# Three products of a fused block in float32r from high and low parts, and one stage of the order moved

## The chip, the cores and the metric

One Trainium2 chip, one of its cores. The number is device time in microseconds (us) for one execution of the whole program on that core; a program's time is the median of its runs. Nothing else runs on the chip.

## The reference, cut to what matters

x is 8 sequences x 1024 positions x 256 channels, all float32. A block is: FFN, attention, the same FFN again.

```
def ffn(x):                      # W_r, W_k, W_v: 256x256
    x_prev = x shifted by one position
    xr = mu_r * x + (1 - mu_r) * x_prev
    xk = mu_k * x + (1 - mu_k) * x_prev
    r = sigmoid(xr @ W_r.T);  k = relu(xk @ W_k.T) ** 2
    return r * (k @ W_v.T)

x = x + 0.5 * ffn(layernorm(x))                    # FFN 1
h = layernorm(x)
q, k, v = h@Wq + bq, (h@Wk + bk)@Wc@We, (h@Wv + bv)@Wc@We
o = causal linear attention of q, k, v, 16 heads of 16, feature elu + 1
y = h + o @ Wo + bo                                # W: the output product
x = x + layernorm(y) * gamma + beta
x = x + 0.5 * ffn(layernorm(x))                    # FFN 2
```

## The kernel before, in words

The work is cut into 32 steps. A step k is a tile of 2 x 128 positions (128 positions of two sequences, side by side; p is 0 or 1 for the sequence) with all 256 channels, which are kept as CI = 2 blocks of 128. Steps 0 to 7 of the pipeline are written out in `fill`, then a hardware loop over two steps at a time (`run`, FIRST = 8, so 24 steps, 12 passes) runs `body`, then `drain` finishes. Each engine has its own fill, body and drain; engines meet only through semaphores, and every engine executes its list strictly in the order written. So the order is written out by hand, engine by engine, and a stage in `body` has a lag: `stage(ffn_V, 1, f1, gate_f2, -5)` in iteration k works on step k - 1. One iteration therefore holds work of FFN 1, attention and FFN 2 for different steps. The steps of an iteration are called stages here.

The stages of TensorE (PE) in an iteration, with the short names used below:

- **T f2, T f1, aT, oT**: transposes of 128x128, 4 each, of the normalised input of FFN 2, of FFN 1, of the attention, and of the attention's result (`ffn_T`, `attn_T`, `output_transpose`).
- **R, K, V** of FFN 1 (f1) and FFN 2 (f2), and **W**, the output product: 256x256x256 products, each 4 matmuls of 128x128 weights with 256 moving columns (`ffn_R`, `ffn_K`, `ffn_V`, `output_product`). In R, V and W the activations are the stationary operand and the weight matrix moves.
- **kT, kv, q, S, O, st, scores**: the rest of the attention.

All three transposes of FFN 1, FFN 2 and attention go through one PSUM bank, `bank_T`. T f1 may begin only when the mixes of FFN 2 have read what T f2 left there: its argument `mixed_f2` waits for `f2.s["xk"]` and `f2.s["xr"]`. What follows T f2 is: ScalarE (ACT) scales the shifted part into `f_w` (`previous_part`, 4 instructions, L860), then VectorE (DVE) makes `f_xk` and `f_xr` (`mix`, 2 + 2 instructions, L1181). What follows oT is `evacuate_output` on ACT (L913: `attnT` from PSUM `bank_B`), and then W on PE, which waits for `A["oT"]`. After V f1 DVE forms the gate (`gate`, L1191, writes `f_t`), after which GpSimd (POOL) adds the residual (`x1_sum`, L1592). After W DVE adds the residual of the attention (`attention_residual`, L1276, writes `y`).

POOL also makes the factors of the layer norms (`x_factors`, `x1_factors`, `x2_factors`, `y_factors`: chains of four or two tiny instructions), `h2_and_bo` (L1606), `x1_and_beta` (L1615), `x3_sum` (L1598) and `states` (L1625 to L1631).

Of the kernel before, what the change touches and what calls it, by code (L numbers as in the profile page):

```python
# [14 lines left out]
def macaron_program(nc, x, Wq, bq, Wk, bk, Wv, bv, Wc, We, Wo, bo, gamma, beta, W_r, W_k, W_v, mu_r, mu_k, out):  # L15
# [15 lines left out]
    B, S, D = x.shape  # L31
# [15 lines left out]
    with ctx:  # L47
        def sb(name, *shape):
            return ctx.enter_context(nc.sbuf_tensor(name, list(shape), F32))

# [54 lines left out]
        f1, f2 = ffn_buffers("f1"), ffn_buffers("f2")  # L105
        x_in = sb("x_in", P, NT, 2, D)
# [223 lines left out]
        def _(pe):  # L330
# [119 lines left out]
            def oT_out(k):  # L450
                evacuated(A["oT"], k)
# [44 lines left out]
            def ffn_V(k, q, f, left, d):

                pe.wait_ge(f.s["ka"], upto(k))
# [4 lines left out]
                for p in range(2):  # L503
                    last = products(psVlast[p] if is_last else psV[:, p, :],
# [111 lines left out]
            def output_product(k, q, left, d):  # L616
                pe.wait_ge(A["oT"], upto(k))
# [3 lines left out]
                for p in range(2):  # L621
                    last = products(psW[:, p, :], lambda ci: attnT[:, ci, p, :], lambda ci: wo_p[:, ci, :])
                last.then_inc(A["wp"], 1)

            def fill():
# [99 lines left out]
                ffn_V(6, 0, f1, gate_f2, -5)  # L725
                output_product(3, 1, O_out, 0)
# [93 lines left out]
        def _(act):  # L820
# [50 lines left out]

            def k_relu(k, q, f):
# [36 lines left out]
            def evacuate_output(k, q):  # L909
# [3 lines left out]
                activation(attnT[:], psOT, ACT.Copy).then_inc(A["oT"], 1)  # L913
# [7 lines left out]
            def fill():  # L921
# [38 lines left out]
                mask_v(2, 0)  # L960
                k_relu(4, 0, f1)
# [5 lines left out]
                exp_q(2, 0)  # L967
                normalise_x2(0, 0)
# [9 lines left out]
                exp_q(3, 1)  # L978
                evacuate_h2T(4, 0)
# [32 lines left out]
                exp_q(5, 1)  # L1012
                evacuate_h2T(6, 0)

            def body(stage):
# [7 lines left out]
                stage(mask_v, 2)  # L1023
                stage(previous_part, 5, f2, psT2)
# [6 lines left out]
                stage(normalise_x1, 1)  # L1031
                stage(evacuate_h2T, 1)
# [51 lines left out]
        def _(dve):  # L1084
# [186 lines left out]

            def attention_residual(k, q):
# [235 lines left out]
        def _(pool):  # L1508
# [78 lines left out]

            def x1_sum(k, q):
# [44 lines left out]
            def fill():  # L1633
# [25 lines left out]
                x1_and_beta(2, 0)  # L1659
                x_factors(6, 0)  # L1660
# [22 lines left out]
            def body(stage):  # L1683
                stage(y_factors, 5)
                stage(x_factors, 0)
# [3 lines left out]
                stage(states, 3)  # L1689
                stage(x1_sum, 1)  # L1690
# [55 lines left out]
```

## Time and profile before

| | us |
|---|---|
| time, median of 3 runs | 689.64 (689.17 to 690.23) |
| the profiled execution, its own time | 691.84 |
| its span in the profile | 690.1 |
| PE busy | 673.0 of the span (98%) |
| DVE, ACT, POOL busy | 497.6, 437.7, 374.8 |
| granted clock of TensorE, mean | 0.995 of full speed |

The profiled execution took 2.2 us longer than the median of the timed runs, and 1.7 us of its time lie outside the span. The profile counts a float32 matmul as two records of MATMUL and two of LDWEIGHTS: R of both FFNs is 64 stages of 4 matmuls and 512 records. A record's duration runs to its modelled end, so consecutive records overlap; how fast a stage goes is read from the difference of two starts.

### The profile page before, as it was taken

The page shows a single profiled execution, that of the slowest core. Times are in us where ns is not written, and L with a number is a line of the kernel's source. Part 1 is how long each engine was busy: PE and PEld are TensorE (multiplying, and loading weights), DVE is VectorE, ACT ScalarE, POOL GpSimd, SP SyncE. Part 2 cuts the span into 40 slices and gives each one's busy share as a digit, 9 for nine tenths or more (in the row PEclk, how much of TensorE's full clock was granted, in tenths as well). Part 3 has the DMA queues.
Part 4 walks back from the last instruction along what each step waited for, and adds up shares of the span by engine and source line. Part 5 has one row for each costly group of instructions (what it writes and reads, how often), then busy time and mean ns, then how long its engine had stood idle before and what let it go on. Part 6 is the DMA issues. An engine that isn't in the chain of part 4 may idle for free.

```text
span 690.1 us, 28746 instructions
## 1 busy us (share of the span) xinstructions
PE 673.0 (98%) x11139; PEld 588.3 (85%) x11139; DVE 497.6 (72%) x1458; ACT 437.7 (63%) x1121; POOL 374.8 (54%) x704
## 2 busy tenths in 40 slices
PE   8799999999999999999999999999999999999997
PEld 7688888887888888888888888888888888888875
DVE  4657766776777777777777777787777778777673
ACT  4566665765667666676767667676766767664633
POOL 4834544563555665555565556566555656644431
PEclk9999999999999999999999999999999999999999
DMA  6110001111110011111011111101111110101201
GB/s 174 58 19 10 11 10 40 20 29 36 40 38 18 24 36 36 38 38 38 9 33 36 36 38 38 38 8 35 36 36 38 38 32 13 35 19 25 58 2 46
DMA packets 64681, 23.56 MB, mean 34 GB/s; under 512 B 46592, under 2 KB 64640, under 8 KB 64640
## 3 DMA queue, kind: packets, MB, share of 16 engines
q1 hardware_dynamic: 63936, 22.83, 13.6%
q8 instruction: 28, 0.46, 0.3%
q10 hardware_dynamic: 704, 0.16, 0.1%
q14 instruction: 13, 0.11, 0.1%
HBM read 12.36 MB, written 10.62 MB: 33 GB/s over the span
## 4 chain that ended last, share of the span: by engine, by line
PE 93%; DVE 2%; POOL 1%; issue 1%; ACT 1%; DMA 1%; SPq 0%; DVEq 0%; POOLq 0%; ACTq 0%
PE bank_K L390 16%; PE bank_R L390 16%; PE bank_V L390 15%; PE bank_R L537 8%; PE bank_B L390 8%; PE bank_T L459 7%; PE bank_B L576 5%; PE bank_A L570 5%; PE bank_A L390 4%; PE bank_B L605 4%; PE bank_K L554 2%; PE bank_B L459 2%; DMA wr_raw<-in_L_ffn_W_r_dram 1%; PE bank_A L544 1%; ACT f_w L860 0%
## 5 line engine op out<-in xcount | busy, mean ns | idle before, releaser
L860 ACT ACTIVATE f_w<-bank_T,omuk 128x256 f32<-128x256 f32 x128 | 53.6, 470 | 121.9 <-PE bank_T L459 121.9
L390 PE MATMUL bank_K<-f_xk,wkT 128*128 128x256 f32 x512 | 122.7, 383 | 2.3 <-DVE f_xk L1181 2.3
L390 PE MATMUL bank_R<-wrT,f_xr 128*128 128x256 f32 x512 | 123.2, 384 | 0.7 <-DVE f_xr L1181 0.7
L390 PE MATMUL bank_V<-wvT,f_ka 128*128 128x256 f32 x508 | 120.6, 380 | 0.0
L1592 POOL TENSOR_TENSOR x<-x_in,f_t 128x512 f32<-128x512 f32 x32 | 40.7, 1272 | 137.6 <-DVE f_t L1191 137.6
L390 PEld LDWEIGHTS bank_K<-f_xk,wkT 128*128 128x128 f32 x512 | 93.4, 192 | 16.3 <-issue 3.1
L390 PEld LDWEIGHTS bank_R<-wrT,f_xr 128*128 128x128 f32 x512 | 95.8, 192 | 13.3 <-DVE f_xr L1181 0.9
L390 PEld LDWEIGHTS bank_V<-wvT,f_ka 128*128 128x128 f32 x508 | 92.0, 190 | 10.7 <-issue 0.4
L1181 DVE SCALAR_TENSOR_TENSOR f_xk<-bank_T,muk,f_w 128x256 f32<-128x256 f32 x128 | 55.9, 478 | 25.3 <-ACT f_w L860 23.9
L1191 DVE SCALAR_TENSOR_TENSOR f_t<-f_th,bank_V 128x512 f32<-128x512 f32 x63 | 43.0, 682 | 29.7 <-ACT f_th L887 13.3
L537 PE MATMUL bank_R<-h2T,wkvq 128*32 128x128 f32 x2048 | 62.5, 274 | 0.0
L390 PE MATMUL bank_B<-wo_p,attnT 128*128 128x256 f32 x256 | 61.0, 381 | 1.1 <-ACT attnT L913 0.9
L1598 POOL TENSOR_TENSOR x<-x,f_t 128x512 f32<-128x512 f32 x31 | 39.5, 1275 | 36.5 <-DVE f_t L1191 36.5
L537 PEld LDWEIGHTS bank_R<-h2T,wkvq 128*32 128x32 f32 x2048 | 54.0, 110 | 4.4 <-issue 1.2
L1181 DVE SCALAR_TENSOR_TENSOR f_xr<-bank_T,mur,f_w 128x256 f32<-128x256 f32 x128 | 55.4, 474 | 1.3 <-ACT f_w L860 1.3
L390 PEld LDWEIGHTS bank_B<-wo_p,attnT 128*128 128x128 f32 x256 | 48.2, 190 | 8.4 <-ACT attnT L913 1.9
L860 ACT ACTIVATE f_w<-bank_T,omur 128x256 f32<-128x256 f32 x128 | 53.6, 479 | 0.0
L1568 POOL TENSOR_TENSOR f_negm<-f_mv,neg_one 128x2 f32<-128x2 f32 x64 | 26.7, 417 | 47.4 <-DVE f_mv L1148 43.4
L874 ACT ACTIVATE f_relu<-bank_K 128x512 f32<-128x512 f32 x64 | 37.6, 588 | 21.5 <-PE bank_K L390 21.5
L1606 POOL TENSOR_TENSOR h2b<-h,bo_rep 128x512 f32<-128x512 f32 x32 | 40.7, 1272 | 12.4 <-DVE y L1276 10.8
L1562 POOL TENSOR_TENSOR f_rstd<-f_veps,neg_half 128x2 f32<-128x2 f32 x64 | 44.2, 690 | 5.0
L1276 DVE TENSOR_TENSOR y<-bank_B,h2b 128x512 f32<-128x512 f32 x32 | 22.1, 692 | 33.4 <-PE bank_B L390 33.4
(133 smaller groups left out, 1377.6 us busy)
## 6 DMA issues: line engine op xcount, KB each, us to landing
x_in<-in_L_attn_x_dram SPq DMA_DIRECT2D x32, 256.0 KB, 2.8
out_dram<-x SPq DMA_DIRECT2D x31, 256.0 KB, 2.1
v_scratch<-vaug SPq DMA_DIRECT2D x64, 34.0 KB
vbd<-v_scratch SPq DMA_DIRECT2D x128, 16.0 KB, 2.2
wk_raw<-in_L_ffn_W_k_dram SPq DMA_DIRECT2D x1, 256.0 KB, 3.7
wr_raw<-in_L_ffn_W_r_dram SPq DMA_DIRECT2D x1, 256.0 KB, 4.5
wv_raw<-in_L_ffn_W_v_dram SPq DMA_DIRECT2D x1, 256.0 KB, 4.8
wq_raw<-in_L_attn_Wq_dram SPq DMA_DIRECT2D x1, 256.0 KB, 3.1
```

Source lines behind the costliest of these rows:

```text
L390: last = mm(out_of, lhs_of(ci), rhs_of(ci), start=ci == 0, stop=ci == CI - 1)
L459: last = tr(ps[:, ci, p, :], src[:, p, ci * P:(ci + 1) * P], ident[:])
L537: last = mm(psQ[o:o + C, g, :], wkvq[:, ci, w:w + C], h2T[:, ci, p, :], start=ci == 0, stop=ci == CI - 1, skip_group_check=True, tile_posi ...
L570: last = mm(psA[j * C:(j + 1) * C, p, n], kbd[p * KV:(p + 1) * KV, n, j, :], qf[p * KV:(p + 1) * KV, q, :, n * C:(n + 1) * C], start=True, ...
L860: last = activation(f.w[:, i, ci, :, 1:], ps[:, ci], ACT.Identity, scale=omu[:, ci:ci + 1])
L874: activation(f.relu[:].rearrange("q c p t -> q (c p t)"), bank_K[:, :], ACT.Relu).then_inc(f.s["relu"], 1)
L1181: last = v.scalar_tensor_tensor(out=f.mixed[name][:, q, ci], in0=ps[:, ci], scalar=mu[:, ci:ci + 1], in1=f.w[:, i, ci, :, 0:P], op0=ALU.mu ...
L1191: v.scalar_tensor_tensor(out=f.t1[:], in0=f.th[:], scalar=1.0, in1=psV, op0=ALU.add, op1=ALU.mult).then_inc(f.s["t1"], 1)
L1562: g_.tensor_tensor(rstd[:], veps[:], neg_half[:], ALU.pow).then_inc(s[names[1]], 1)
L1592: g_.tensor_tensor(x1[:, q], x_in[:, k % NT], f1.t1[:], ALU.add).then_inc(f1.s["y"], 1)
L1598: g_.tensor_tensor(x3[:, q], x2[:, q], f2.t1[:], ALU.add).then_inc(f2.s["y"], 1)
L1606: g_.tensor_tensor(h2b[:, q], h2[:], bo_rep[:].unsqueeze(1).broadcast_to([P, 2, D]), ALU.add).then_inc(A["h2b"], 1)
```

## The change

Three stages of the iteration get another form: R and V of FFN 1 and W. Each operand is kept as two tiles of type float32r: the high part (a copy in float32r) and the low part (the operand less its high part). A product of 4 float32 matmuls becomes 12 float32r matmuls of the same 128x128 by 256 shape: high by high, high by low, low by high, for both blocks of channels and both p.

The weights are split once, in fill: 3 copies on ACT, 3 subtractions on POOL. The activations are split in every iteration: `high_part` on ACT for xr and for ka, `low_part` on POOL for xr and for ka, and for the attention's result the existing `evacuate_output` writes the high part itself, and `output_low` on DVE makes the low part from PSUM. PE waits for the low parts. The split holds for R of steps 7 to 31, V of 7 to 30, W of 3 to 27, which is what the loop does, and one R and one W at the end of fill. K of both FFNs, R and V of FFN 2 stay as they are.

In PE's body T f1 moves from behind W to ahead of it.

```diff
+        f1.split = {"xr": sb_split("f1_xr_s", CI, 2, P), "ka": sb_split("f1_ka_s", CI, 2, P)}
+        f1.split_steps = {"xr": (7, 31), "ka": (7, 30)}
+        attnT_s = sb_split("attnT_s", CI, 2, P)
+        OUT_SPLIT = (3, 27)
...
+            def split_products(out_of, lhs_of, rhs_of):
+
+                terms = [(hl, hr, ci) for hl, hr in ((0, 0), (0, 1), (1, 0)) for ci in range(CI)]
+                for n, (hl, hr, ci) in enumerate(terms):
+                    last = mm(out_of, lhs_of(hl, ci), rhs_of(hr, ci), start=n == 0, stop=n == len(terms) - 1)
+                return last
+            def operand_ready(f, name, k):
+
+                if name in f.split and is_split(k, f.split_steps[name]):
+                    pe.wait_ge(f.low[name], since(f.split_steps[name], k))
...
             def ffn_R(k, q, f, left, d):
-                pe.wait_ge(f.s["xr"], upto(k))
+                operand_ready(f, "xr", k)
...
             def output_product(k, q, left, d):
-                pe.wait_ge(A["oT"], upto(k))
+                if is_split(k, OUT_SPLIT):
+                    pe.wait_ge(output_low_done, since(OUT_SPLIT, k))
...
# PE, body
                 stage(ffn_V, 1, f1, gate_f2, -5)
+                stage(ffn_T, 0, f1, psT1, mixed_f2, -5)
                 stage(output_product, 4, O_out, 0)
-                stage(ffn_T, 0, f1, psT1, mixed_f2, -5)
...
# ACT
+            def high_part(k, q, f, name, product):
+
+                act.wait_ge(f.s[name], upto(k))
+                if has(k - 1):
+                    act.wait_ge(f.s[product], upto(k - 1))
+                activation(f.split[name][:, 0], f.full[name][:, q], ACT.Copy).then_inc(f.high[name], 1)
...
                 stage(mask_v, 2)
+                stage(high_part, 1, f1, "ka", "vp")
                 stage(previous_part, 5, f2, psT2)
...
                 stage(normalise_x1, 1)
+                stage(high_part, 0, f1, "xr", "rp")
                 stage(evacuate_h2T, 1)
...
# DVE
+            def output_low(k, q):
+
+                dve.wait_ge(A["oT"], upto(k))
+                v.tensor_tensor(attnT_s[:, 1], psOT, attnT_s[:, 0].bitcast(F32),
+                                ALU.subtract).then_inc(output_low_done, 1)
...
                 stage(mix, 6, f2, psT2, "xr", 1, mur, "rp")
+                stage(output_low, 5)
                 stage(gate, 2, f1)
...
# POOL
+            def low_part(k, q, f, name):
+
+                pool.wait_ge(f.high[name], since(f.split_steps[name], k))
+                g_.tensor_tensor(f.split[name][:, 1], f.full[name][:, q], f.split[name][:, 0].bitcast(F32),
+                                 ALU.subtract).then_inc(f.low[name], 1)
...
                 stage(y_factors, 5)
+                stage(low_part, 1, f1, "xr")
                 stage(x_factors, 0)
...
                 stage(states, 3)
+                stage(low_part, 1, f1, "ka")
                 stage(x1_sum, 1)
```

Where the change moves instructions, first on PE, at the end of one iteration and the start of the next: T f2, R f1, oT, V f1, W, T f1, K f2 before (the first `bank_T<-ident,f_h` is T f2, the second T f1):

```order
L459 MATMUL bank_T<-ident,f_h 128x128 x4
L390 MATMUL bank_R<-wrT,f_xr 128x256 x4
L459 MATMUL bank_B<-ident,attn 128x128 x4
L390 MATMUL bank_V<-wvT,f_ka 128x256 x4
L390 MATMUL bank_B<-wo_p,attnT 128x256 x4
L468 REGISTER_ALU
L459 MATMUL bank_T<-ident,f_h 128x128 x4
L390 MATMUL bank_K<-f_xk,wkT 128x256 x4
```

and now:

```order
L507 MATMUL bank_T<-ident,f_h 128x128 x4
L424 MATMUL bank_R<-wr_s,f_xr_s 128x256 x12
L507 MATMUL bank_B<-ident,attn 128x128 x4
L424 MATMUL bank_V<-wv_s,f_ka_s 128x256 x12
L516 REGISTER_ALU
L507 MATMUL bank_T<-ident,f_h 128x128 x4
L424 MATMUL bank_B<-wo_s,attnT_s 128x256 x12
L417 MATMUL bank_K<-f_xk,wkT 128x256 x4
```

T f1 stands directly behind V f1, with R, oT and V between T f2 and it, where it had R, oT, V and W. Second, on DVE, the instructions from the mixes of FFN 2 to the residual of the attention, before:

```order
L1256 TENSOR_TENSOR am<-bank_A,causal 128x1024
L1181 SCALAR_TENSOR_TENSOR f_xk<-bank_T,muk,f_w 128x256 x2
L1181 SCALAR_TENSOR_TENSOR f_xr<-bank_T,mur,f_w 128x256 x2
L1191 SCALAR_TENSOR_TENSOR f_t<-f_th,bank_V 128x512
L1276 TENSOR_TENSOR y<-bank_B,h2b 128x512
```

and now:

```order
L1340 TENSOR_TENSOR am<-bank_A,causal 128x1024
L1265 SCALAR_TENSOR_TENSOR f_xk<-bank_T,muk,f_w 128x256 x2
L1265 SCALAR_TENSOR_TENSOR f_xr<-bank_T,mur,f_w 128x256 x2
L1359 TENSOR_TENSOR attnT_s<-bank_B,attnT_s 128x512
L1275 SCALAR_TENSOR_TENSOR f_t<-f_th,bank_V 128x512
L1366 TENSOR_TENSOR y<-bank_B,h2b 128x512
```

`output_low` stands behind all four mixes of FFN 2 and ahead of the gate of FFN 1.

## Rows read from the trace of the kernel before

**Rows 1.** Busy us (records) of PE, PEld, DVE, ACT, POOL in one iteration; clock; DMA.

```profile
300.12:320.32 20.20, 20.20 (x347) 17.93 (x346) 15.34 (x46) 13.58 (x35) 11.63 (x22) 1.00 0.14 33
```

**Rows 2.** PE in time order, one iteration: start us, us, engine, instructions.

```profile
299.92 0.66 PE L459 MATMUL bank_T<-ident,f_h 128*128 128x128 f32 x4
300.41 1.89 PE L390 MATMUL bank_R<-wrT,f_xr 128*128 128x256 f32 x8
302.14 0.60 PE L459 MATMUL bank_B<-ident,attn 128*128 128x128 f32 x4
302.58 1.89 PE L390 MATMUL bank_V<-wvT,f_ka 128*128 128x256 f32 x8
304.31 1.89 PE L390 MATMUL bank_B<-wo_p,attnT 128*128 128x256 f32 x8
306.03 0.60 PE L459 MATMUL bank_T<-ident,f_h 128*128 128x128 f32 x4
306.47 1.89 PE L390 MATMUL bank_K<-f_xk,wkT 128*128 128x256 f32 x8
...
311.76 0.60 PE L459 MATMUL bank_T<-ident,h 128*128 128x128 f32 x4
```

**Rows 3.** The same view: T f2 at the loop's first and last iteration.

```profile
134.32 0.66 PE L459 MATMUL bank_T<-ident,f_h 128*128 128x128 f32 x4
...
623.06 0.66 PE L459 MATMUL bank_T<-ident,f_h 128*128 128x128 f32 x4
```

**Rows 4.** Groups by form: us busy, mean ns of one record.

```profile
L336 PE MATMUL bank_R<-ident 128*128 128x128 f32 x18 | 2.2, 275 | 0.0
...
L390 PEld LDWEIGHTS bank_R<-wrT,f_xr 128*128 128x128 f32 x512 | 95.8, 192 | 13.3 <-DVE f_xr L1181 0.9 <-issue 0.2
...
L459 PEld LDWEIGHTS bank_B<-ident,attn 128*128 128x128 f32 x128 | 16.0, 142 | 3.3 <-DVE attn L1269 0.3 <-issue 0.2
```

**Rows 5.** ACT in time order, the same iteration.

```profile
300.61 0.84 ACT L860 ACTIVATE f_w<-bank_T,omuk 128x256 f32<-128x256 f32 x2 [2.23 <-PE bank_T L459]
301.34 0.84 ACT L860 ACTIVATE f_w<-bank_T,omur 128x256 f32<-128x256 f32 x2
302.31 0.21 ACT L863 ACTIVATE f_carry<-f_w 128x8 f32 x1
302.78 0.60 ACT L913 ACTIVATE attnT<-bank_B 128x512 f32<-128x512 f32 x1 [0.25 <-PE bank_B L459]
...
309.85 1.09 ACT L831 ACTIVATE h<-x,a_nmr,a_rstd 128x256 f32<-128x256 f32 x2
312.40 0.60 ACT L870 ACTIVATE h2T<-bank_T 128x512 f32<-128x512 f32 x1 [1.46 <-PE bank_T L459]
```

**Rows 6.** DVE in time order, the same iteration.

```profile
302.21 0.88 DVE L1181 SCALAR_TENSOR_TENSOR f_xk<-bank_T,muk,f_w 128x256 f32<-128x256 f32 x2 [0.51 <-ACT f_w L860]
303.01 0.86 DVE L1181 SCALAR_TENSOR_TENSOR f_xr<-bank_T,mur,f_w 128x256 f32<-128x256 f32 x2
304.57 0.69 DVE L1191 SCALAR_TENSOR_TENSOR f_t<-f_th,bank_V 128x512 f32<-128x512 f32 x1 [0.70 <-ACT f_th L887]
306.31 0.69 DVE L1276 TENSOR_TENSOR y<-bank_B,h2b 128x512 f32<-128x512 f32 x1 [1.05 <-PE bank_B L390]
```

**Rows 7.** POOL in time order: around the new places of its two stages.

```profile
300.35 0.40 POOL L1631 TENSOR_TENSOR st_carry<-sp,st 128x68 f32 x1
305.57 1.27 POOL L1592 TENSOR_TENSOR x<-x_in,f_t 128x512 f32<-128x512 f32 x1 [4.81 <-DVE f_t L1191]
...
318.37 1.28 POOL L1598 TENSOR_TENSOR x<-x,f_t 128x512 f32<-128x512 f32 x1 [0.57 <-DVE f_t L1191]
```

**Rows 8.** In fill: `attnT`, the W that waited for it, and the next stage.

```profile
72.16 0.58 ACT L913 ACTIVATE attnT<-bank_B 128x512 f32<-128x512 f32 x1
...
72.79 1.99 PE L390 MATMUL bank_B<-wo_p,attnT 128*128 128x256 f32 x8 [0.95 <-ACT attnT L913]
74.62 0.60 PE L459 MATMUL bank_T<-ident,f_h 128*128 128x128 f32 x4
```

More of the change, by code:

```diff
@@ L6 @@
 F32 = mybir.dt.float32
+F32R = mybir.dt.float32r
 ALU = mybir.AluOpType
@@ L233, in upto, with is_split, since @@
             return min(k, LAST) + 1 if isinstance(k, int) else k + 1
+        def is_split(k, steps):
+            return not isinstance(k, int) or steps[0] <= k <= steps[1]
+        def since(steps, k):
+            return k - steps[0] + 1
         block = ctx.enter_context(nc.Block())
@@ L450, in oT_out @@
             def oT_out(k):
-                evacuated(A["oT"], k)
+                if has(k) and is_split(k, OUT_SPLIT):
+                    pe.wait_ge(output_low_done, since(OUT_SPLIT, k))
+                else:
+                    evacuated(A["oT"], k)
             def W_out(k):
@@ L492, in ffn_R @@
                 for p in range(2):
+                    if "xr" in f.split and is_split(k, f.split_steps["xr"]):
+                        last = split_products(psR[:, p, :], lambda h, ci: f.split["xr"][:, h, ci, p, :],
+                                              lambda h, ci: wr_s[:, h, ci, :])
+                        continue
                     last = products(psR[:, p, :], lambda ci: f.xr[:, q, ci, p, :], lambda ci: wrT[:, ci, :])
@@ L503, in ffn_V @@
                 for p in range(2):
+                    if "ka" in f.split and is_split(k, f.split_steps["ka"]):
+                        last = split_products(psV[:, p, :], lambda h, ci: f.split["ka"][:, h, ci, p, :],
+                                              lambda h, ci: wv_s[:, h, ci, :])
+                        if p == 1:
+                            last.then_inc(f.s["vp"], 1)
+                        continue
                     last = products(psVlast[p] if is_last else psV[:, p, :],
@@ L616, in output_product @@
             def output_product(k, q, left, d):
[L617 removed]
+                if is_split(k, OUT_SPLIT):
+                    pe.wait_ge(output_low_done, since(OUT_SPLIT, k))
+                else:
+                    pe.wait_ge(A["oT"], upto(k))
                 left(k + d)
@@ L621, in output_product @@
                 for p in range(2):
+                    if is_split(k, OUT_SPLIT):
+                        last = split_products(psW[:, p, :], lambda h, ci: attnT_s[:, h, ci, p, :],
+                                              lambda h, ci: wo_s[:, h, ci, :])
+                        continue
                     last = products(psW[:, p, :], lambda ci: attnT[:, ci, p, :], lambda ci: wo_p[:, ci, :])
@@ L912, in evacuate_output @@
                     act.wait_ge(A["wp"], upto(k - 1))
-                activation(attnT[:], psOT, ACT.Copy).then_inc(A["oT"], 1)
+                activation(attnT_s[:, 0] if is_split(k, OUT_SPLIT) else attnT[:], psOT, ACT.Copy).then_inc(A["oT"], 1)
             def mask_v(k, q):
@@ L1434, in drain @@
                 mix(26, 0, f2, psT2, "xk", 0, muk, "kp")
+                output_low(27, 1)
                 gate(30, 0, f1)
@@ L1695, in drain @@
                 y_factors(27, 1)
+                low_part(31, 1, f1, "xr")
                 x1_and_beta(29, 1)
```

33 lines of the change are left out of this document (32 added, 1 removed).

## The prediction

> **What bounds the kernel now.** I read the windows of one iteration first, then the order in time of each engine in it. In the window TensorE (PE) is busy 20.20 of 20.20 us at full clock (1.00, the higher level, 2.4 GHz), with DVE at 15.34, ACT at 13.58 and POOL at 11.63 [rows 1]. The list of PE in time shows no gap in the iteration: each stage starts where the one before lets it [rows 2]. From the first T f2 of the loop to the last, 134.32 to 623.06, are 488.74 us [rows 3]: 24 iterations of 20.20 (484.8) and 3.9 us lost once. So only what happens between two T f2 counts, 24 times over. Busy PE is not yet all: a shorter stage pays only if the next one is not waiting for another engine. So I ask for each stage what it waits for, and how close that is.
>
> **The price of a matmul.** R f1 to oT, V to W and W to T f1 are 1.73, 1.73 and 1.72 us from start to start [rows 2], for 8 records each: 0.216 a record of 256 columns. At 2.4 GHz 256 columns take 0.107 us, so a record streams its columns twice and a float32 matmul four times; with 128 columns both the load and the stream are shorter, and the idle products come at 2.2/18 = 0.122 us [rows 4]. Loads of weights are hidden in it: one lasts 192 ns [rows 4], and if load and stream stood in line, 0.216 would have to hold both, and the 128-column record would be about 0.16, not 0.122.
>
> No float32r matmul is in the trace. Its floor is one stream of 256 columns, 0.107. Its ceilings: as slow as a float32 record, 0.216, or as a whole float32 matmul, 0.43. I take 0.110: half a float32 record is 0.108, and a transpose, whose load of 128 columns lasts 142 ns where the float32 one lasts 192 [rows 4], so about one stream of 128 columns (0.053) less, goes at 0.44/4 = 0.110 [rows 2], which shows that such loads can follow each other that fast. A stage is then 12 x 0.110 = 1.32 us in place of 1.73, 0.41 less; three of them 1.23 per iteration, 24 x 1.23 = 29.5 us in all, if PE never waits.
>
> The Trainium skill, FP8 and Floating Point Precision, TensorE Precision Notes, has true FP32 as four passes through the array and the array as natively about FP22, and the trace agrees on the four (4 x 0.107 = 0.43 a matmul); it does not state the speed of float32r, and by its reading of one pass the sum above stands. Against the change speaks the Trainium skill, TensorE: Matmul & The Clock Gate, What overlaps and what doesn't: a load overlaps running matmuls only when the row group differs. By that rule a load would stand in line with each of the 12 streams. The trace speaks against it, since 0.122 us is too short for both at 128 columns; as a mechanism of this kernel, with 0.053 us of load ahead of 0.107 of stream, it is the lower end of rival B below, 714.
>
> **Does PE wait? The walk.** Times t are from the start of T f2 (299.92). Now R f1 starts at 0.49, oT 2.22, V f1 2.66, W 4.39, T f1 6.11, K f2 6.55 [rows 2]. Everything behind K f2 is unchanged on PE, so the question is where K f2 starts.
>
> With 1.32 per stage: R f1 0.49, oT 1.81, V f1 2.25, done at 3.57. Next stands T f1, and it needs `bank_T` free: both mixes of FFN 2. Those hang on T f2, not on what PE does in between: ACT starts `f_w` at 0.69 and ends at 301.34 + 0.84, t = 2.26 [rows 5]; DVE mixes from 2.29 to 303.01 + 0.86, t = 3.95 [rows 6]. Before, T f1 came at 6.11 and had 2.2 us in hand; now it would come at 3.57 and waits until 3.95. A start after a wait comes 0.05 us behind the releaser (72.16 + 0.58 = 72.74, W at 72.79), and the stage then takes 1.83 where the others take 1.73, 0.10 more [rows 8]. T f1: 4.00.
>
> Then W. It needs `output_low`, which stands on DVE behind the four mixes. ACT has the high part of oT early: `f_carry` ends at t = 2.60, oT (from 1.81) is then in PSUM, so 0.60 us from about 2.6 gives 3.2 [rows 5]. DVE goes on at about 3.9 (its next instruction starts some 0.07 before the last one's end, as 303.01 against 302.21 + 0.88 [rows 6]) for 0.69 us, the price of `y`, which also reads 128x512 from PSUM [rows 6]: 4.58. W: 4.63, where T f1 (4.00 + 0.44 + 0.10 = 4.54) would have let it start. K f2: 4.63 + 1.32 + 0.10 = **6.05 instead of 6.55: 0.50 us an iteration, not 1.23.** The missing 0.73 is PE waiting for the chain T f2, `f_w`, mixes, `output_low`. Were T f1 still behind W, K f2 would come at 4.63 + 1.42 + 0.44 = 6.49, so moving it is worth nearly all of the 0.50: T f1 fills the wait for `output_low`.
>
> **The added work and what hides it.**
> - `low_part` of ka on POOL: 1.27 us (a 128x512 subtraction priced as the additions) behind `states`, which ends at t = 300.35 + 0.40 = 0.83, with 4.81 us idle behind it [rows 7]. Done at about 2.1, and V f1 is due at 2.25. That is a tie; if it comes late, V has until 2.6 before T f1 (4.00) feels it, since 2.6 + 1.32 is 3.9. Its high part on ACT falls in the 2.23 us idle ahead of `f_w` [rows 5].
> - `low_part` of xr: 1.27 on POOL ahead of `x_factors`. It delays the factors of the next layer norms by up to 0.4; `x3_sum` behind them has 0.57 idle ahead of it [rows 7], which takes it up. R f1 needs it 7 us later. Its high part on ACT, 0.6, falls in the 1.46 idle ahead of `h2T` [rows 5].
> - `output_low` delays the gate of FFN 1, which now has 0.70 idle ahead of it [rows 6]: it starts at about 4.5 as before (304.57 is 4.65), so `x1_sum` is not late. `y` follows W: at 306.31 - 304.31 = 2.00 behind its start, less 0.41, plus 0.10, so t = 6.32, as before (6.39).
> - What is closest next is aT: it needs `h` from ACT, now ended at 309.85 + 1.09 = 310.94, t = 11.02, a chain from `y` over POOL that moves with `y` to 10.95. aT comes at 311.76, t = 11.84, now 11.34. 0.4 in hand, some 0.2 of it for the load that goes ahead. No wait.
> - Engine sums: DVE 15.34 + 0.69 = 16.0, ACT 13.58 + 1.2 = 14.8, POOL 11.63 + 2.54 = 14.2, all under 19.7 [rows 1].
> - Fill: three weight splits lie beside waits of ACT and POOL; W(3) there gains 0.41 and waits about as much for its `output_low` behind the mixes. I take +0.3 in all, between 0 and 1.5. Drain is unchanged.
>
> **Sum.** 24 x 0.50 = 12.0 less, 0.3 more: the profiled execution's 691.84 becomes 680.1; the median stands 2.2 below it, so **678**.
>
> **Rivals.**
> - A, no waiting: the full 29.5 us, about 660. For it: nothing in the chain is longer than now, and if DVE's part were done by 3.6 both waits would be gone. Against it: four ends read from rows put the mixes at 3.95, whatever PE does.
> - B, the load of float32r weights does not hide, or a record streams twice as a float32 one does: 0.16 to 0.216 a record. Stages of 1.92 to 2.59; T f1 and W then wait for nothing, K f2 at 0.49 + 0.44 + 0.44 + 0.44 + 3 stages = 7.57 to 9.58, so 1.0 to 3.0 us more per iteration: 714 to 762. It decides from 0.152 us a record on: there 4.63 + 12 x 0.152 + 0.10 is 6.55. For it: no row of such a matmul, and three times as many loads as matmuls now. Against: the 0.110 of the transposes.
> - C, the waits grow: `low_part` of ka over 0.4 late, or the delayed factors or `h` in turn make aT or T f2 wait. 0.5 more per iteration brings it to no change, 690; half of that to 684.
> - D, the load rate binds a little: 0.122 to 0.135 a record (the float32 load at 128 columns, and four loads in 0.54). R and V only eat their own wait (V ends at 4.17 at most), W pays 12 x 0.012 to 0.025: K f2 at 6.2 to 6.35, 8 to 5 us gained, 682 to 685. It is the upper end of the forecast rather than another case.
>
> **How the numbers follow.** Forecast with D 0.62 (its own range 675 to 685), A and what lies between it and the forecast 0.11, C 0.12, B 0.15. 0.2% is 1.4 us, about what a measurement of this kernel tells from no change. Faster: forecast, A and half of C or a little more, 0.79; same: some of C, 0.05; slower: B and the rest of C, 0.16. The range leaves out the far part of A and B: 667 to 687.
>
> **What would show it.** T f2 to T f2 19.7 us; R f1 to oT 1.32; V f1 to T f1 1.75, T f1 released by `f_xr` of FFN 2; T f1 to W 0.63, W released by `attnT_s` from DVE; K f2 to the next T f2 13.65 as before. It is wrong if the float32r stage is not 1.3 us, if the four mixes end earlier than 3.95 behind T f2, or if a wait shows at V f1 or aT.

## The result, and the profile after

| | before | changed |
|---|---|---|
| median of 7 runs each | 689.17 us | 684.23 us |
| range of them | 688.45 to 690.23 | 683.59 to 686.43 |
| profiled execution, its own time | 691.84 | 684.23 |
| its span | 690.1 | 682.2 |

The ratio is 0.9936, interval 0.992 to 0.9951: faster, by 4.9 us (0.6%), where 11.6 were forecast. The time lies in the range, inside the case of D; the gain is less than half of the forecast's.

One iteration and the next, by the view of windows (columns as in [rows 1], which has 20.20 us):

```profile
316.67:336.56 19.89, 19.54 (x361) 17.78 (x357) 16.37 (x47) 14.81 (x37) 14.29 (x24) 1.00 0.14 33
336.56:356.36 19.80, 19.55 (x363) 17.80 (x358) 16.09 (x47) 14.70 (x37) 14.14 (x24) 1.00 0.15 33
```

A mean of 19.845 us, 0.355 less. PE is no longer busy throughout: 19.54 of 19.89, and the rest is one wait. PE in time order, against [rows 2]:

```profile
316.67 0.65 PE L507 MATMUL bank_T<-ident,f_h 128*128 128x128 f32 x4
317.08 1.68 PE L424 MATMUL bank_R<-wr_s,f_xr_s 128*128 128x256 f32 x12
318.59 0.60 PE L507 MATMUL bank_B<-ident,attn 128*128 128x128 f32 x4
318.95 1.67 PE L424 MATMUL bank_V<-wv_s,f_ka_s 128*128 128x256 f32 x12
320.96 0.65 PE L507 MATMUL bank_T<-ident,f_h 128*128 128x128 f32 x4 [0.35 <-DVE f_xr L1265]
321.37 1.70 PE L424 MATMUL bank_B<-wo_s,attnT_s 128*128 128x256 f32 x12
322.91 1.89 PE L417 MATMUL bank_K<-f_xk,wkT 128*128 128x256 f32 x8
...
336.56 0.66 PE L507 MATMUL bank_T<-ident,f_h 128*128 128x128 f32 x4
```

R f1 with oT behind it takes 318.95 - 317.08 = 1.87 us where [rows 2] have 2.17: 0.30 less, 0.41 forecast; R f1 to oT by itself is 1.51, where the forecast had 1.32. T f1 waits for the mix of FFN 2, as foretold. With t counted from the start of T f2, K f2 comes at t = 6.24 (6.14 in the other iteration), not at 6.55. What T f1 and W wait for, on ACT and DVE, against [rows 5, 6], and the two low parts on POOL, against [rows 7]:

```profile
317.36 0.84 ACT L926 ACTIVATE f_w<-bank_T,omuk 128x256 f32<-128x256 f32 x2 [1.34 <-PE bank_T L507]
318.09 0.84 ACT L926 ACTIVATE f_w<-bank_T,omur 128x256 f32<-128x256 f32 x2
...
319.23 0.60 ACT L991 ACTIVATE attnT_s<-bank_B 128x512 fp32r<-128x512 f32 x1
```
```profile
319.06 0.88 DVE L1265 SCALAR_TENSOR_TENSOR f_xk<-bank_T,muk,f_w 128x256 f32<-128x256 f32 x2 [0.62 <-ACT f_w L926]
319.86 0.86 DVE L1265 SCALAR_TENSOR_TENSOR f_xr<-bank_T,mur,f_w 128x256 f32<-128x256 f32 x2
320.64 0.68 DVE L1359 TENSOR_TENSOR attnT_s<-bank_B,attnT_s 128x512 fp32r<-128x512 f32 x1
...
323.18 0.69 DVE L1366 TENSOR_TENSOR y<-bank_B,h2b 128x512 f32<-128x512 f32 x1 [1.26 <-PE bank_B L424]
```
```profile
317.46 1.30 POOL L1688 TENSOR_TENSOR f_ka_s<-f_ka,f_ka_s 128x512 fp32r<-128x512 f32 x1
...
328.74 1.26 POOL L1688 TENSOR_TENSOR f_xr_s<-f_xr,f_xr_s 128x512 fp32r<-128x512 f32 x1
```

The chain keeps its length: `f_w` ends at t = 2.26, the mixes at 4.05 (3.96 in the other iteration), `output_low` at 4.65 (4.55). Then the loop's two ends, against [rows 3], with each wait and stop of PE above half a microsecond between them, and behind them the one stop for which no row names a releaser:

```profile
134.13 0.66 PE L507 MATMUL bank_T<-ident,f_h 128*128 128x128 f32 x4
...
137.26 1.69 PE L424 MATMUL bank_V<-wv_s,f_ka_s 128*128 128x256 f32 x12 [0.61 <-POOL f_ka_s L1688]
...
155.42 0.67 PE L628 MATMUL bank_A<-qf,kbd 64*32 64x128 f32 x32 [1.47 <-issue]
177.39 0.45 PE L628 MATMUL bank_A<-qf,kbd 64*32 64x128 f32 x15 [1.55 <-issue]
614.32 0.66 PE L507 MATMUL bank_T<-ident,f_h 128*128 128x128 f32 x4
643.41 0.43 PE L663 MATMUL bank_B<-st,qf 64*32 64x68 f32 x22 [0.86 <-issue]
```

614.32 - 134.13 = 480.19: 24 x 19.845 = 476.3, and 3.9 lost once. The stops of 1.47, 1.55 and 0.86 us stand inside a stage, where no row names a releaser. V f1 waits for the low part of ka once, in the loop's first iteration; in the steady ones it does not. (Behind the loop both kernels have four more waits, of 0.63 to 0.93 us, for DVE and ACT.) Before has one stop inside a stage in its loop, of 1.83 us, and R f1 behind it is slow; the last row is the window of that R f1, with the columns of [rows 1]:

```profile
156.45 0.45 PE L570 MATMUL bank_A<-qf,kbd 64*32 64x128 f32 x15 [1.83 <-issue]
...
157.36 3.54 PE L390 MATMUL bank_R<-wrT,f_xr 128*128 128x256 f32 x8
```
```profile
157.30:160.70 3.40, 3.40 (x10) 2.65 (x9) 2.32 (x5) 1.78 (x5) 0.00 (x0) 0.50 0.40 93
```

The granted clock is 0.50 there, the lower level (1.2 GHz), right behind the stop: oT starts at 160.74, so R f1 takes 3.38 us and not 1.73. So the 3.9 us that [rows 3] lose once are the stop, 1.83, and 1.65 of clock, and only 0.4 beside them.

### The profile page after: what moved, and what is told of

Same layout as the page of the kernel before. It is cut to its first block, busy times and chain, and to the rows that moved or that the text cites. A ratio compares the mean times of both kernels' runs of the same rounds, so it can differ in the third digit from the quotient of the medians.

```text
span 682.2 us, 29552 instructions
## 1 busy us (share of the span) xinstructions
PE 654.6 (96%) x11435; PEld 582.3 (85%) x11435; DVE 520.4 (76%) x1483; ACT 467.7 (69%) x1173; POOL 438.8 (64%) x756
## 4 chain that ended last, share of the span: by engine, by line
PE 85%; issue 4%; ACT 4%; DVE 3%; POOL 2%; DMA 1%; SPq 0%; DVEq 0%; POOLq 0%; ACTq 0%
PE bank_K L417 16%; PE bank_R L417 10%; PE bank_V L417 9%; PE bank_R L595 9%; PE bank_T L507 7%; PE bank_B L424 5%; PE bank_B L634 5%; PE bank_A L628 5%; PE bank_A L417 4%; PE bank_B L663 4%; ACT f_w L926 3%; PE bank_V L424 3%; PE bank_R L424 3%; PE bank_K L612 2%; PE bank_B L417 2%
## 5 line engine op out<-in xcount | busy, mean ns | idle before, releaser
L417 PE MATMUL bank_V<-wvT,f_ka 128*128 128x256 f32 x316 | 75.1, 380 | 0.0
L417 PE MATMUL bank_R<-wrT,f_xr 128*128 128x256 f32 x312 | 74.2, 381 | 0.7 <-DVE f_xr L1265 0.7
L417 PEld LDWEIGHTS bank_R<-wrT,f_xr 128*128 128x128 f32 x312 | 58.7, 190 | 9.2 <-DVE f_xr L1265 1.1
L417 PEld LDWEIGHTS bank_V<-wvT,f_ka 128*128 128x128 f32 x316 | 57.4, 190 | 7.0 <-issue 0.4
L897 ACT ACTIVATE f_h<-x,f_nmr,f_rstd 128x256 f32<-128x256 f32 x64 | 35.1, 596 | 22.9 <-POOL f_nmr L1663 22.7
L1275 DVE SCALAR_TENSOR_TENSOR f_t<-f_th,bank_V 128x512 f32<-128x512 f32 x63 | 42.8, 679 | 10.3 <-issue 6.0
L507 PE MATMUL bank_T<-ident,f_h 128*128 128x128 f32 x256 | 41.9, 287 | 8.7 <-DVE f_xr L1265 6.4
L897 ACT ACTIVATE h<-x,a_nmr,a_rstd 128x256 f32<-128x256 f32 x64 | 34.9, 592 | 21.5 <-POOL a_nmr L1663 18.2
```

What stands on the lines that cost most here:

```text
L417: last = mm(out_of, lhs_of(ci), rhs_of(ci), start=ci == 0, stop=ci == CI - 1)
L507: last = tr(ps[:, ci, p, :], src[:, p, ci * P:(ci + 1) * P], ident[:])
L897: last = activation(dst[:, p, :], src[:, p, :], ACT.Identity, bias=nmr[:, p:p + 1], scale=rstd[:, p:p + 1])
L1275: v.scalar_tensor_tensor(out=f.t1[:], in0=f.th[:], scalar=1.0, in1=psV, op0=ALU.add, op1=ALU.mult).then_inc(f.s["t1"], 1)
```

## The experiments

All ratios are to the kernel before. "Iteration" is the mean distance from T f2 to T f2 in the middle of the loop; the last column has the stops of PE with no releaser where the first two iterations end, near 156 and 178 us (in e3 the second stands at T f2, in e12 in R f1).

| run | median us | ratio, interval | iteration us | stops, us |
|---|---|---|---|---|
| e1_copy | 688.94 | 1.0004, 0.999 to 1.0017 | 20.20 | 0.96 |
| e8_move_only | 689.73 | 1.0008, 0.9995 to 1.0022 | 20.20 | 1.56 |
| e9_changed_again | 684.21 | 0.9922, 0.9899 to 0.9944 | 19.84 | 2.01, 1.83 |
| e2_t_behind | 694.68 | 1.0092, 1.0073 to 1.0111 | 20.29 | 1.20, 1.23 |
| e3_w_only | 684.74 | 0.9953, 0.9933 to 0.9974 | 19.90 | 1.31, 1.55 |
| e10_r_float32 | 684.70 | 0.9937, 0.9908 to 0.9966 | 19.84 | 1.88, 1.73 |
| e4_t2_ahead | 677.48 | 0.984, 0.9816 to 0.9865 | 19.62 | 0.65, 0.39 |
| e6_t2_w_only | 691.83 | 1.0056, 1.004 to 1.0071 | 20.21 | 0.80 |
| e7_t2_first | 676.75 | 0.983, 0.9809 to 0.985 | 19.59 | 0.86, 0.36 |
| e11_t2_kf | 684.89 | 0.9926, 0.9898 to 0.9955 | 19.88 | 0.72, 0.36 |
| e12_t1_twice | 701.48 | 1.0172, 1.0135 to 1.021 | 20.63 | 1.86, 0.54 |

**e1_copy: the kernel before, unchanged.**

> The kernel before, unchanged, once more. It tells how far a profiled execution and the median of the timed runs of one and the same program lie apart: in the first profile of it 2.7 us (691.84 against 689.17), with one stretch of 3.4 us at half the clock around R f1 at 157.4 us, where R takes 3.4 us to the next stage instead of 1.73. Theory 1 (that stretch is an accident of the one execution): the new profile shows the loop at 20.20 us an iteration, and without such a stretch its time is within 0.8 us of the median; with one, again about 2 us above it. Theory 2 (the profiler always costs this kernel 2 us, the changed one nothing): 2 to 3 us above the median again, with no such stretch. Ratio to the kernel before 1.000 +- 0.002.

Its profiled execution took 689.25 us, its median is 688.94. So an execution under the profiler does not stand 2.2 us above the median. The execution shown of before was a long one, by 2.6 us, and its trace says why: its stop is 1.83 us and not 0.96, and the half clock behind it costs 1.65, where the copy's clock is 1.00 through the whole loop. The copy's loop takes 486.30 us (134.15 to 620.45), 1.5 beyond 24 x 20.20, where [rows 3] have 3.9 beyond. The timed executions go the same way. Of the 73 executions of before with a clock on record, the 7 with a mean granted clock of 1.000 have a median of 687.2 us, the 25 with 0.995 one of 690.2, and the one with 0.990 took 692.4; those with 0.997 and 0.998 lie between, at 688.4 and 689.6.

**e2_t_behind: the changed kernel with T f1 behind W.**

```diff
-                stage(ffn_T, 0, f1, psT1, mixed_f2, -5)
                 stage(output_product, 4, O_out, 0)
+                stage(ffn_T, 0, f1, psT1, mixed_f2, -5)
```

> The changed kernel with T f1 put back behind W, all three float32r products kept. Theory 1 (W is held by the chain T f2, f_w, mixes, output_low, which ends 4.65 us behind T f2 whatever PE does): PE waits some 0.9 us ahead of W (V f1 ends at 3.82, W starts at 4.70), T f1 starts at 6.2, K f2 at 6.7 instead of 6.2 in the changed kernel and 6.55 before; an iteration of 20.2 to 20.35 us, so 690 to 693 us, no gain at all from the three products. Theory 2 (the gain comes from the cheaper products, 0.2 us each, and the wait for the mixes at T f1 is the only one): K f2 at 0.41 + 1.51 + 0.36 + 1.54 + 1.54 + 0.41 = 5.8, an iteration of 19.45, about 675 us.

```profile
318.18 0.66 PE L507 MATMUL bank_T<-ident,f_h 128*128 128x128 f32 x4
...
320.45 1.67 PE L424 MATMUL bank_V<-wv_s,f_ka_s 128*128 128x256 f32 x12
322.88 1.69 PE L424 MATMUL bank_B<-wo_s,attnT_s 128*128 128x256 f32 x12 [0.76 <-DVE attnT_s L1359]
324.42 0.60 PE L507 MATMUL bank_T<-ident,f_h 128*128 128x128 f32 x4
324.85 1.89 PE L417 MATMUL bank_K<-f_xk,wkT 128*128 128x256 f32 x8
```

W starts at t = 4.70, where it starts in the changed kernel too, T f1 costs its 0.43 behind it, and K f2 stands at 6.67. Three float32r products without the move lose time. W hangs on the chain, not on PE's own work.

**e8_move_only: before with T f1 ahead of W, all in float32.** The edit is the opposite swap, in the kernel before.

> The kernel before with T f1 ahead of W and nothing else. Theory 1 (the move only fills a wait that the cheaper products open): T f1 is due at 4.39, the mixes end at 3.95, no wait, an iteration stays at 20.20 and the time at 689. Theory 2 (the move itself gains, because T f1's chain starts earlier): below 20.1. Slower would mean that something behind T f1 or W (y, aT) has less in hand than I think.

Nothing changes: the move is worth 24 x (20.29 - 19.845) = 10.7 us with the three products, and nothing by itself.

**e3_w_only and e10_r_float32: R and V of FFN 1, or R alone, as before.** In e3 neither has high and low parts, in e10 R has none; the order stays the changed one. The edit of e10, cut:

```diff
-        f1.split = {"xr": sb_split("f1_xr_s", CI, 2, P), "ka": sb_split("f1_ka_s", CI, 2, P)}
+        f1.split = {"ka": sb_split("f1_ka_s", CI, 2, P)}
...
-                high_weight(wr_s, wrT, w_ready, 2)
...
-                stage(high_part, 0, f1, "xr", "rp")
...
-                stage(low_part, 1, f1, "xr")
```

> The changed kernel with R and V of FFN 1 in float32 again (their splits on ACT and POOL gone too); W in float32r, T f1 ahead of it. Theory 1 (the chain sets the end of this part): R and V at 1.73 end at 4.39, just behind the mixes (4.05), so T f1 no longer waits and starts at 4.4, W at 4.83, K f2 at 6.35; an iteration of 20.0 us, 0.15 us more than the changed kernel although two products give back 0.22 us each; about 687 us. Theory 2 (the added work of ACT and POOL is what costs): without their 2.5 us on POOL and 1.2 us on ACT the iteration gets shorter than the changed kernel's 19.85. Theory 3 (each product is worth its 0.2 us): 19.85 + 0.44 = 20.3, 694 us.

> The changed kernel with R of FFN 1 alone back in float32, its splits on ACT and POOL gone. Theory 1 (R's saving of 0.30 us falls into the wait for the mixes at T f1): R 1.73, so V f1 ends at 4.1 behind T f2, just where f_xr lets T f1 go (4.05 and some 0.15 more); an iteration of 19.80 to 19.90 us, the same as the changed kernel, 684 us. The subtraction x<-z on DVE, 0.75 us a piece in the changed kernel and 0.48 before, is 0.48 again without the low part of xr on POOL beside it. Theory 2 (every product is worth its price): 20.15 us, 691.

In the trace of e3:

```profile
319.37 1.89 PE L417 MATMUL bank_V<-wvT,f_ka 128*128 128x256 f32 x8
321.10 0.60 PE L507 MATMUL bank_T<-ident,f_h 128*128 128x128 f32 x4
321.45 1.68 PE L424 MATMUL bank_B<-wo_s,attnT_s 128*128 128x256 f32 x12
322.97 1.89 PE L417 MATMUL bank_K<-f_xk,wkT 128*128 128x256 f32 x8
```

With W alone in float32r PE waits for nothing in the loop and the iteration is 19.90, 0.30 less than before: one stage's saving, in full. R and V together add 0.055 of the 0.60 that they cost less; PE hands the rest back at T f1. Taking R back alone changes nothing that can be told.

**e4_t2_ahead and e6_t2_w_only: start the chain earlier.** T f2 goes ahead of the scores on PE, and the mixes of FFN 2, `output_low` and the gate of FFN 1 ahead of `causal_mask` on DVE (one lag less each, the ends of fill and drain to match). In e6 R and V are float32 besides.

```diff
-                stage(scores, 2)
                 stage(ffn_T, 4, f2, psT2, h2T_out, 3)
+                stage(scores, 2)
...
+                stage(mix, 5, f2, psT2, "xk", 0, muk, "kp")
+                stage(mix, 5, f2, psT2, "xr", 1, mur, "rp")
+                stage(output_low, 4)
+                stage(gate, 1, f1)
                 stage(causal_mask, 3)
...
-                stage(mix, 6, f2, psT2, "xk", 0, muk, "kp")
-                stage(mix, 6, f2, psT2, "xr", 1, mur, "rp")
-                stage(output_low, 5)
-                stage(gate, 2, f1)
```

> The changed kernel with the chain started earlier: on PE T f2 ahead of the scores (1.2 us earlier, relative to R f1), on DVE the mixes of FFN 2, output_low and the gate ahead of the causal mask. No product is changed. Theory 1 (PE waits only because the chain starts at T f2): both waits are gone, W starts at 4.2 behind where T f2 stood, an iteration is 13.65 + 0.41 + 1.51 + 0.36 + 1.54 + 0.44 + 1.54 = 19.45 us, about 674 to 675 us, and PE is busy without a gap in the iteration. It could fall short by 0.1 to 0.2 us if the low part of ka on POOL, which ends 0.1 us ahead of V f1, comes late. Theory 2 (another engine's sum, DVE or POOL, is the bound now): the waits move elsewhere, 19.85 stays.

> The order of the run with T f2 ahead of the scores, but R and V of FFN 1 in float32 again, W in float32r. With the waits gone every product should be worth its price. Theory 1: an iteration of 19.62 + 2 x 0.22 = 20.06 us, 9 to 10 us more than with all three products (677.5), about 687; in the changed kernel's own order the same two products were worth 0.05. Theory 2 (R and V in float32r are worth nothing in any order, because the added work of ACT and POOL takes it back): 19.6 to 19.7.

In the trace of e4:

```profile
313.03 0.87 PE L663 MATMUL bank_B<-st,qf 64*32 64x68 f32 x64
313.83 0.66 PE L507 MATMUL bank_T<-ident,f_h 128*128 128x128 f32 x4
314.42 1.16 PE L628 MATMUL bank_A<-qf,kbd 64*32 64x128 f32 x64
315.50 1.70 PE L424 MATMUL bank_R<-wr_s,f_xr_s 128*128 128x256 f32 x12
317.04 0.60 PE L507 MATMUL bank_B<-ident,attn 128*128 128x128 f32 x4
317.40 1.67 PE L424 MATMUL bank_V<-wv_s,f_ka_s 128*128 128x256 f32 x12
318.91 0.60 PE L507 MATMUL bank_T<-ident,f_h 128*128 128x128 f32 x4
319.26 1.68 PE L424 MATMUL bank_B<-wo_s,attnT_s 128*128 128x256 f32 x12
320.78 1.89 PE L417 MATMUL bank_K<-f_xk,wkT 128*128 128x256 f32 x8
```

No row has a wait, and the window of an iteration has PE busy 19.63 of 19.63. Both kernels without waits differ by 20.21 - 19.62 = 0.59, so R and V are worth 0.30 each as soon as PE need not wait: this shows that the chain, and not the price of the products, had eaten them. The new order has a price: the scores used to overlap the end of `attend_states` (st), and with T f2 between them they don't. So 20.20 - 3 x 0.29 + about 0.29 is 19.62, and e6, with one product, is back at 20.21. e6 is yet 3.0 us slower by its median than before beside it (688.79), and its profiled execution is 1.9 us longer than the copy's. Counted from R f1, since T f2 stands elsewhere, these 1.9 are 0.7 in the fill (135.36 against 134.64), 0.6 in the loop (to 622.24 against 620.95) and 0.6 in the drain (67.2 us against 66.6 to the end). e4 beats both kernels, by 11 and about 7 us.

**e7_t2_first and e11_t2_kf: T f2 ahead of st too, to get the overlap back.** In e11 `k_feature` (kf) goes behind `causal_mask` on DVE besides.

```diff
-                stage(attend_states, 3)
                 stage(ffn_T, 4, f2, psT2, h2T_out, 3)
+                stage(attend_states, 3)
```
```diff
-                stage(k_feature, 2)
...
                 stage(causal_mask, 3)
+                stage(k_feature, 2)
```

> All three products in float32r, T f2 one more stage earlier, ahead of the product with the states (st), so that st and the scores stand side by side again. In the run with T f2 between them st to R f1 took 2.47 us, T f2 in it, against 2.19 in the changed kernel, so the transposes cost 0.28 more there. Theory 1 (two neighbouring stages that use half of the rows overlap, and T f2 broke that): an iteration of 19.35 us, 671 us. T f2 then comes at 11.9 behind K f2, and its input from ACT is ready at 11.9: if it is late, PE waits up to 0.15 there. Theory 2 (the switch to and from 128x128 transposes costs the same at any place): 19.6, 677.

> All three products in float32r, T f2 ahead of the product with the states, and on DVE the key feature kf behind the causal mask instead of ahead of the mixes. In the run without this last step kf took 1.19 us instead of 0.28 while POOL made the low part of ka, and held the mixes back to 3.1 us behind the end of f_w's first half. Theory 1 (kf is held by POOL's use of SBUF, and T f1's wait there was its effect): the mixes start at f_w's end, T f1 does not wait, an iteration of 19.50 us, 674 us. Theory 2 (whatever DVE does beside the low part is slowed): the mixes take 0.9 us longer instead, 19.6 as now.

From the first of T f2, st and scores to R f1 are 314.90 - 312.58 = 2.32 us in e7, where e4 has 2.47: half of the overlap is back. But the iteration is 19.59, not the 19.35 of theory 1. kf, now beside the low part of ka on POOL, takes 1187 ns instead of 303, and the mixes stand behind it:

```profile
L1318 DVE SCALAR_TENSOR_TENSOR kf<-yk,ek 128x128 f32<-128x128 f32 x18 | 21.4, 1187 | 0.0
```

The same group of e4, in the same stretch (240 to 600 us):

```profile
L1318 DVE SCALAR_TENSOR_TENSOR kf<-yk,ek 128x128 f32<-128x128 f32 x18 | 5.5, 303 | 0.0
```

How much of the iteration the late mixes cost is not shown: in the iterations of e7 in the middle of the loop PE has no wait above 0.1 us. In e11, where theory 1 had 19.50, kf meets `x1_sum` of POOL instead and takes 671 ns, `y` comes later, and in every second iteration PE waits 0.34 us at T f2 for `f_h`, the end of the chain that rival C spoke of. Neither theory of e11 had that; its iteration is 19.88. e7 has the lowest median, 676.75, but its interval and that of e4 overlap: between these two nothing is shown.

**e5_probe: 84 products that nothing reads, ahead of the first work.** 24 float32r matmuls of 128 stationary columns and 512 moving, 24 with 256 moving, 24 with 64 stationary and 256 moving, 12 float32 (24 records) of 256.

> The changed kernel with 84 products that nothing uses ahead of its work, in four rows: 24 in float32r with 128 stationary and 512 moving columns, 24 with 128 and 256, 24 with 64 and 256, and 12 in float32 with 128 and 256 (24 records). They tell what a float32r matmul's 0.126 us is made of. Theory 1 (the load of 128 columns comes at most every 0.12 us, and the stream of 256 takes 0.107): 0.216 a record at 512 columns (stream), 0.12 to 0.126 at 256, 0.107 to 0.11 at 256 with half the stationary columns, 0.216 a record in float32. Theory 2 (float32r streams 256 columns in 0.126, a sixth slower than one pass): about 0.25 at 512, 0.126 with 64 stationary columns as well. The time is some 10 us longer than the changed kernel's and says nothing.

```profile
5.04 6.99 PE L367 MATMUL bank_R<-probe_m,probe_w 128*128 128x512 f32 x24
11.86 3.03 PE L367 MATMUL bank_V<-probe_m,probe_w 128*128 128x256 f32 x24
14.73 2.89 PE L367 MATMUL bank_A<-probe_m,probe_w 128*64 128x256 f32 x24
17.46 5.34 PE L367 MATMUL bank_B<-probe_f,ident 128*128 128x256 f32 x24
22.64 0.60 PE L390 MATMUL bank_K<-ident,wk_raw 128*128 128x128 f32 x4
```

From start to start and per record: 2.87/24 = 0.120 us for a float32r record of 256 columns, 0.114 with half the stationary columns, 5.18/24 = 0.216 for float32. The median of this kernel says nothing, since the work is added. The row with 512 columns has two paces: its first records come 0.43 us apart, though the view of windows has the granted clock at 1.00 there, and the 17 from 8.00 to 11.86 us 3.86/17 = 0.227 apart. That second pace tells what the 0.120 is made of, and neither theory had it: 256 columns more cost 0.107, one stream, so each record pays about 0.013 beside its stream, and with half the stationary columns about 0.007 (0.114 less 0.107). What a record pays beside its stream thus goes with the stationary columns, and it is added to the stream even where that takes 0.213.

The probe has a second finding, on the stops. It is the changed kernel, and its loop starts 17 us later (151.56). That loop has one stop in its first two iterations, of 1.27 us, and loses 1.3 us beyond 24 x 19.84, where the changed kernel loses 3.9.

**e12_t1_twice: before, with the four transposes of T f1 in the loop issued twice.**

```diff
                 pe.wait_ge(f.s["h"], upto(k))
+                if f is f1 and not isinstance(k, int):
+                    for p in range(2):
+                        for ci in range(CI):
+                            tr(ps[:, ci, p, :], f.h[:, p, ci * P:(ci + 1) * P], ident[:])
                 transposes(ps, f.h, f.s["hTp"])
```

> The kernel before with the four transposes of T f1 in the loop issued twice, so that one iteration has as many matmul and load records more as the float32r W adds (four of each), without any new operand, wait or other engine's work. Priced by the transposes of before, 0.44 us an iteration, 24 of them 10.6 us: about 699.5. In the profiles so far the kernels of the old order (before, its copy, the move alone) have one stop above 0.5 us inside the scores of the first two iterations of the loop, 0.96 to 1.83 us, and those with float32r products and the changed order have two, 1.2 to 2.0 us each. If a longer program is enough for the second stop, it shows here too, near 178 us, and the loop from the first T f2 to the last is 24 x 20.64 plus about 3, the median about 701. If the second stop belongs to the float32r products or to what feeds them, there is one stop here, and the median is about 699.5. Were a repeated transpose hidden in a wait of PE, which no row suggests, the iteration would stay 20.20.

The iteration rises by 0.43, 10.3 us in 24; the median rises by 12.2. A second stop is there, of 0.54 us at 179.01, in R f1 and not in the scores, and the loop loses 3.1 us beyond its steady pace, where the copy lost 1.5. So a second stop can come without float32r, a third as long as the changed kernel's. It is one profile, and what sets the length stays open.

**e9_changed_again: the changed kernel, unchanged.**

> The changed kernel, unchanged, once more. In its first profile the first two passes of the loop have stops of 1.47 and 1.55 us inside the scores, between two of their 64 records, where no stage begins, and the third and later passes none; the copy of the kernel before had 0.96 us there in all, its first profile 1.83. Theory 1 (the stops belong to the loading of the loop's instructions and vary from execution to execution): the loop again at 19.79 and 19.90 us in turn, stops of 1 to 4 us in all at its start. Theory 2 (they belong to the changed program): 3.0 us again. Ratio to the kernel before 0.992 to 0.995.

The ratio repeats. Its profiled execution, 687.62, is 3.4 above its median and has both stops again, longer, with the same steady iterations, 19.89 and 19.80. Behind each of the two the granted clock is 0.50 for 3.4 us (157.75 to 161.16 and 181.64 to 185.05), which the first profile of the changed kernel has nowhere in its loop. e10 has one such stretch, from 155.0 to 158.4. The stops of 1.83 (before and e9), 1.88 and 2.01 us have one behind them, the 1.86 of e12 and those of 1.73 and less do not; what decides it is not shown.

## Why the prediction was wrong in size and right in its mechanism

**Right.**
- The chain T f2, `f_w`, mixes, `output_low` holds PE, not PE's own work, and T f1 and W are released by the two instructions named. Starting that chain earlier (e4) pays what the products save; e2 leaves W where the chain puts it.
- The move was said to be worth nearly all of the gain. It is worth more: without it (e2) the iteration is 0.09 longer than before, with it 0.355 shorter.
- K f2 to the next T f2 is 336.56 - 322.91 = 13.65, as before. In the steady iterations V f1 and aT have no wait; the low part of ka ends at t = 2.09, the tie of 2.1 against V at 2.28. In the loop's first iteration the tie is lost: V f1 waits 0.61, and K f2 comes at 6.54.
- A load of float32r weights hides. The Trainium skill, TensorE: Matmul & The Clock Gate, What overlaps and what doesn't, lets a load overlap only with another row group; here every load covers the full rows, and by that rule a record would take at least the 0.16 us of rival B; measured are 0.120, and 0.122 before, so the trace contradicts it.

**The step that failed first: the price of a record.** "I take 0.110", from the transposes, whose load lasts 142 ns. The load of the float32r weights lasts as long as the float32 one, and so does the load of the idle products of before, which the prediction took for shorter:

```profile
L424 PEld LDWEIGHTS bank_R<-wr_s,f_xr_s 128*128 128x128 f32 x300 | 37.4, 191 | 0.0
```
```profile
L336 PEld LDWEIGHTS bank_R<-ident 128*128 128x128 f32 x18 | 2.2, 192 | 0.1
```

With oT's 0.43 taken off, the stage is 12 x 0.120 = 1.44 us, not 1.32: the nearest row was the one of 0.122 [rows 4], that of D, with a load of 192 ns, and not the transposes'. e5 measured it by itself. At W, the only stage that does not wait for its own saving, it costs 0.12 an iteration, 2.9 us of the 12.0. The start of W, 4.655 on the mean for 4.63, costs 0.6; T f1 starts 0.24 behind the mixes and not 0.05, but then has only 0.41 to W, so that this hardly counts. What is left is 24 x 0.355 = 8.5.

**The second failed term, put at nothing: what is lost once.** Copy and changed kernel, profiled execution against profiled execution (each within 0.3 us of its median): 8.5 from the iterations, less 3.9 - 1.5 = 2.4 at the loop's start, less 0.83 in the drain (67.88 us from the last T f2 to the end, 67.05 in the copy; 0.86 is the stop inside st), less 0.3 outside the span, is 5.0; 689.25 - 684.23 = 5.0. Of the 2.4, 1.55 are the second stop, 0.5 the first, which is longer (1.47 for 0.96), and 0.3 the wait of V f1. "Drain is unchanged" was wrong, and the loop's start was not looked at, though [rows 3] showed 3.9 us lost once. The fill, for which 0.3 were added, costs nothing: the first T f2 stands at 134.13, the copy's at 134.15. The medians bear out a loss beside the iterations: 24 iterations give 8.6 us in e9 and e10 and 7.2 in e3, and the medians lie 6.0, 5.5 and 3.8 below those of before measured beside them.

The three profiles of kernels in float32 with the iteration of before (before, e1, e8) have one stop there. The five with float32r products and T f2 in its old place have two, 1.20 to 2.01 each (the table and the rows above), but the probe, whose loop is the changed kernel's and starts later, has one. The four with T f2 moved have 0.36 to 0.86, and e12 has a second without float32r. So the second stop came with longer programs and is not a property of the loop alone. In the trace the instruction queue moves in this stretch (8 packets from 100 to 155 us, 3 from 155 to 182, at most one in the 58 us behind); that PE waits there for its instructions fits, but before and its copy have the same counts with one stop, so it is argued, not shown. The drain's stop is 0 in some versions and up to 0.86 in others, and its cause is open.

**The 2.2 us subtracted at the end** were an accident of the one execution shown, a longer stop and a stretch at half clock: e1 stands at its median.

**The rivals.** D named the right price and its row; its 682 to 685 holds the median, but that is in part luck: D had 8 to 5 us gained in the iterations, these gave 8.5, and the rest was lost where D had nothing. A is excluded by the wait, B by the price. Of C's two mechanisms, the late low part of ka happens once, in the first iteration, for 0.3 us; T f2 waits for its input in e11, and in e7 once, by 0.86 us in the loop's last iteration.

## What to carry to other kernels

Cheaper matmuls pay only up to the chain that starts at an early stage of the same loop: add the chain up first, and start its first stage earlier together with the cheaper products (here 4.9 us became 11). Price an operation that no trace shows by the row with the same load and the same shape, and take the steady iteration and the once-only losses at the loop's ends as two separate sums. One profiled execution can stand 2 to 3 us off its median; look in it for stretches of lower granted clock, and take a second profile of the unchanged kernel, before a difference of that size is read as the change's.

## What the runs showed of the hardware

**DVE beside POOL.** `x<-z` on DVE reads two SBUF tensors. The group over the whole run in the changed kernel, and in e10, in which POOL has no low part of xr:

```profile
L1390 DVE SCALAR_TENSOR_TENSOR x<-z,y_rstd,x1b 128x256 f32<-128x256 f32 x64 | 42.3, 699 | 0.5 <-POOL y_rstd L1654 0.2 <-DVE z L1378 0.2
```
```profile
L1387 DVE SCALAR_TENSOR_TENSOR x<-z,y_rstd,x1b 128x256 f32<-128x256 f32 x64 | 28.2, 481 | 0.5 <-DVE z L1375 0.2 <-POOL y_rstd L1651 0.2
```

699 against 481 ns (480 before), and 1187 against 303 for kf in e7. There kf stands beside the low part of ka and ends 0.16 us behind it:

```profile
315.30 1.22 DVE L1318 SCALAR_TENSOR_TENSOR kf<-yk,ek 128x128 f32<-128x128 f32 x1
```
```profile
315.06 1.30 POOL L1688 TENSOR_TENSOR f_ka_s<-f_ka,f_ka_s 128x512 fp32r<-128x512 f32 x1
```

The mixes, with one operand in PSUM, keep their 0.88 for two in e11, where they start at 317.35 beside a low part of ka from 316.99 to 318.29. The Trainium skill, SBUF — State Buffer, SBUF: two separate sides, has DVE and GpSimd share one pair of SBUF ports: a DVE instruction with two SBUF inputs and a GpSimd one exclude each other, and whichever starts first holds the pair to its end. The trace agrees, with kf held until about the low part's end, and the forecast had priced the low parts by POOL's time alone.

**Overlap on PE.** st and the scores, neighbours in before, save about 0.29 us an iteration, which transposes between them take away (2.47 us from st to R f1 in e4 against 2.19 in the changed kernel): the order of two stages has a price even where PE never waits.
